# A relational graph layer: eight projected tables against sums per basis followed by the basis matrices

## What was changed

The table of projections and the stage that fills it are gone, and so is `Wrel`. The gathers take rows of `rows1` (x after the first layer) by `src`. For each group VectorE turns the edge types into four shares per edge and multiplies the selection matrices by them, so that a chunk has a 128x512 right-hand side (four bases of 128 columns). TensorE sums the group's rows per basis into a full PSUM bank, ScalarE copies the 128x512 sums to SBUF, and four 128x128 matmuls with the bases' matrices give the group's result. `residual_norm` turns x on TensorE, since no stage keeps it turned in `state` any more.

```diff
@@ -355,14 +353,6 @@
                                           ALU.mult, ALU.add))
 
                 dve.wait_ge(sem("copied"), 26 * 16)
-                for r in range(RELS):
-                    c(nc.vector.tensor_scalar(Wrel[:, r, :], Vs[:, 0, :], comp[:, r * BASES:r * BASES + 1],
-                                              None, ALU.mult))
-                    for b in range(1, BASES):
-                        j = r * BASES + b
-                        c(nc.vector.scalar_tensor_tensor(out=Wrel[:, r, :], in0=Vs[:, b, :],
-                                                         scalar=comp[:, j:j + 1], in1=Wrel[:, r, :],
-                                                         op0=ALU.mult, op1=ALU.add))
                 dve.wait_ge(sem("pe"), NL + 3)
                 nc.vector.tensor_copy(WattT[:, :], psum[:, 4, 0:P]).then_inc(sem("act"), 1)
                 dve.wait_ge(sem("pe"), NL + 4)
@@ -482,69 +472,111 @@
                 pool.dma_reset(range(sem("g0").num, sem("g3").num + 1))
             return stage_index
 
-        def gather_pass(table, list_T, weights):
+        based = [state[:, v * K * BASES * WIN:(v + 1) * K * BASES * WIN].rearrange(
+            "p (k b j) -> p k b j", b=BASES, j=WIN) for v in range(2)]
+
+        def bases_pass(table):
+
+
+            tout_f = tout[:, :, :].rearrange("p a w -> p (a w)")
+            is_type = tout_f[:, 0:K * RELS].rearrange("p (k r) -> p k r", r=RELS)
+            shares = tout_f[:, K * RELS:K * RELS * (1 + BASES)].rearrange("p (k b r) -> p k b r", b=BASES, r=RELS)
+            sums = [tout_f[:, (v + 1) * BASES * WIN:(v + 2) * BASES * WIN] for v in range(2)]
+            share = psum[:, 4, 0:K * BASES].rearrange("p (k b) -> p k b", b=BASES)
+            numbers = psum[:, 5, 0:WIN]
+            comps = comp[:, :].rearrange("p (r b) -> p b r", b=BASES)
 
             with nc.Block() as block:
-                stage_index = gather_engines(block, table, list_T, D)
+                stage_index = gather_engines(block, table, srcT, D)
 
                 @block.scalar
                 def _(act):
+                    for u in range(RING):
+                        stage_index(u, u, act)
                     with act.Fori(0, NG // RING) as it:
                         for u in range(RING):
-                            stage_index(it * RING + u, u, act)
+                            n = it * RING + u
+                            act.wait_ge(sem("slot"), n + (RING + 1))
+                            act.wait_ge(sem("proj"), n + 1)
+                            nc.scalar.activation(sums[u % 2], psum[:, u % 2, :], ACT.Copy
+                                                 ).then_inc(sem("tA"), 1)
+                            stage_index(n + RING, u, act)
 
                 @block.vector
                 def _(dve):
+                    c = Chain(dve, "dve")
+
                     def select(n, v):
+                        types = typeT[:, bass.ds(n * K, K)].unsqueeze(2).to_broadcast([P, K, RELS])
+                        a = c.mark(nc.vector.tensor_tensor(
+                            is_type, types, iota_row[:, 0:RELS].unsqueeze(1).to_broadcast([P, K, RELS]),
+                            ALU.is_equal))
+                        b = c.mark(nc.vector.tensor_tensor(
+                            sel[:, v, :, :], numbers.unsqueeze(1).to_broadcast([P, K, WIN]),
+                            dstrel[:, bass.ds(n * K, K)].unsqueeze(2).to_broadcast([P, K, WIN]), ALU.is_equal))
+                        c.need(a)
+                        c(nc.vector.tensor_tensor(
+                            shares, is_type.unsqueeze(2).to_broadcast([P, K, BASES, RELS]),
+                            comps.unsqueeze(1).to_broadcast([P, K, BASES, RELS]), ALU.mult))
+                        c(nc.vector.tensor_reduce(share, shares, axis=AX.X, op=ALU.add))
+                        c.need(b)
                         dve.wait_ge(sem("slot"), n + 3)
-                        for k in range(K):
-                            t = dstrel[:, bass.ds(n * K + k, 1)]
-                            if weights is None:
-                                ins = nc.vector.tensor_scalar(sel[:, v, k, :], iota_row[:, :], t, None,
-                                                              ALU.is_equal)
-                            else:
-                                ins = nc.vector.tensor_scalar(sel[:, v, k, :], iota_row[:, :], t,
-                                                              weights[:, bass.ds(n * K + k, 1)],
-                                                              ALU.is_equal, ALU.mult)
-                        ins.then_inc(sem("selected"), 1)
-
+                        nc.vector.tensor_tensor(
+                            based[v], sel[:, v, :, :].unsqueeze(2).to_broadcast([P, K, BASES, WIN]),
+                            share.unsqueeze(3).to_broadcast([P, K, BASES, WIN]), ALU.mult
+                        ).then_inc(sem("selected"), 1)
+
+                    c(nc.vector.tensor_copy(numbers, iota_row[:, :]))
                     nc.vector.memset(sq[:, 0:1], 0.0).then_inc(sem("added"), 2)
                     select(0, 0)
+                    before = c.n
                     with dve.Fori(0, NG // RING) as it:
+                        c.off, c.per, c.n = it * (RING * 4) + before, RING * 4, 0
                         for u in range(RING):
                             n = it * RING + u
                             select(n + 1, (u + 1) % 2)
                             b = dve.value_load(base_i[0:1, bass.ds(n, 1)], min_val=0, max_val=N)
-                            dve.wait_ge(sem("slot"), n + RING + 1)
+                            dve.wait_ge(sem("proj"), n + 3)
                             dve.wait_ge(sem("added"), n + 2)
                             win = acc[:, bass.ds(b, WIN)]
-                            nc.vector.tensor_tensor(win, win, psum[:, u % 2, 0:WIN], ALU.add
+                            nc.vector.tensor_tensor(win, win, psum[:, 2 + u % 2, 0:WIN], ALU.add
                                                     ).then_inc(sem("added"), 1)
+                        c.end()
 
                 @block.tensor
                 def _(pe):
                     pe.sem_inc(sem("slot"), RING)
+                    pe.sem_inc(sem("proj"), 2)
+                    pe.sem_inc(sem("tA"), 2)
                     with pe.Fori(0, NG // RING) as it:
                         for u in range(RING):
                             n = it * RING + u
                             pe.wait_ge(sem(f"g{u}"), it * (16 * K) + 16 * K)
                             pe.wait_ge(sem("selected"), n + 1)
+                            pe.wait_ge(sem("tA"), n + 1)
+                            for k in range(K):
+                                last = nc.tensor.matmul(
+                                    psum[:, u % 2, :], ring[:, u, k, 0:D],
+                                    based[u % 2][:, k, :, :].rearrange("p b j -> p (b j)"),
+                                    start=(k == 0), stop=(k == K - 1))
+                            last.then_inc(sem("slot"), 1)
+                            pe.wait_ge(sem("tA"), n + 3)
                             pe.wait_ge(sem("added"), n + 1)
-                            for k in range(K):
-                                last = nc.tensor.matmul(psum[:, u % 2, 0:WIN], ring[:, u, k, 0:D],
-                                                        sel[:, u % 2, k, :], start=(k == 0),
-                                                        stop=(k == K - 1))
-                            last.then_inc(sem("slot"), 1)
+                            for b in range(BASES):
+                                last = nc.tensor.matmul(psum[:, 2 + u % 2, 0:WIN], Vs[:, b, :],
+                                                        sums[u % 2][:, b * WIN:(b + 1) * WIN],
+                                                        start=(b == 0), stop=(b == BASES - 1))
+                            last.then_inc(sem("proj"), 1)
             fence()
 
         def rounds_w():
             return nc.values_load(rounds[0:1, 0:1], min_val=1, max_val=TILES)
 
-        def segment_sum(table, list_T, weights):
+        def bases_sum(table):
             start_rounds()
             with nc.Fori(0, rounds_w()):
                 round_setup(WIN, False)
-                gather_pass(table, list_T, weights)
+                bases_pass(table)
 
...
@@ -1624,7 +1656,8 @@
                         act.wait_ge(sem("rowsT"), b + 1)
                         cols = bass.ds(b * BW, BW)
                         if kind == "rel":
-                            nc.scalar.activation(xT[:, u, :], state[:, cols], ACT.Copy)
+                            act.wait_ge(sem("xTready"), b + 1)
+                            nc.scalar.activation(xT[:, u, :], pblk(2 + u), ACT.Copy)
                         if kind == "att":
                             nc.scalar.activation(xT[0:STW, u, :], state[0:STW, cols], ACT.Copy)
                         if kind == "rel":
```

(123 more changed lines are left out.)

## What the kernel has to compute

```python
# x (12500, 128) f32; src, dst, edge_type_8 (200000,); weight (4, 128, 128); w_comp (8, 4)
def _L1_gnn_ref(h, weight, w_comp, root_weight, bias, src, dst, rel_type):
    B, I, O = weight.shape
    R = w_comp.shape[0]
    W = (w_comp @ weight.reshape(B, I * O)).reshape(R, I, O)
    proj = jnp.einsum('ni,rio->nro', h, W)
    msg = proj[src, rel_type]
    agg = jax.ops.segment_sum(msg, dst, num_segments=h.shape[0])
    out = h @ root_weight + agg + bias
    return jax.nn.relu(out)
...
x = _layernorm(x + _L0_gnn_ref(...)); x = _layernorm(x + _L1_gnn_ref(...))   # then layers 2 and 3
```

## Baseline

| what | value |
|---|---|
| time, median of 3 (lowest to highest) | 12585.91 us (12578.85 to 12598.91) |
| the profiled execution: its own time, its span | 12587.45 us, 12585.6 us |
| busy in the whole span: PE, DVE, ACT, POOL | 7884.2, 6209.3, 2585.1, 5921.3 us |
| the fourth layer's gathers (`att_table`), same issue loop, 1592 of them | 1617.7 us busy, 1016 ns each; 1283.0 us idle before them, 835.1 of it until ACT wrote `idx` |
| the second layer's gathers (`rel_table`), 1568 of them, idle before them | 800.8 us; in all until ACT wrote `idx`: 306.5 us, in 56 waits |

### Profiler output for the unedited kernel

One profiled execution on the slowest core, in us unless ns is written; L12 is line 12 of the kernel. 1 busy time (PEld: TensorE's weight loads), 2 busy tenths in 40 slices (PEclk: granted clock), 3 DMA queues, 4 the chain that ended last, 5 costly groups with the idle time before them and its releaser, 6 DMA issues. The chain is left out here.

```text
span 12585.6 us, 276682 instructions
## 1 busy us (share of the span) xinstructions
PE 7884.2 (63%) x88261; PEld 6867.4 (55%) x88297; DVE 6209.3 (49%) x21526; ACT 2585.1 (21%) x7283; POOL 5921.3 (47%) x5927
## 2 busy tenths in 40 slices
PE   5858999979999974222223347777734555555555
PEld 5847888868888842222222336666633444444443
DVE  8975666646666652111111445555563444444446
ACT  3542222222222231000000111111112222222223
POOL 2324444424444414666666325555523555555552
PEclk8879999999999986555565669999966655555655
DMA  1024544435544453111111234333421111111113
GB/s 34 0 60 116 118 119 116 118 107 118 119 119 117 118 165 109 45 45 45 46 45 45 66 90 104 101 99 99 103 75 46 39 38 38 39 38 38 39 39 61
DMA packets 906850, 968.13 MB, mean 77 GB/s; under 512 B 141573, under 2 KB 801261, under 8 KB 906413
## 3 DMA queue, kind: packets, MB, share of 16 engines
q1 hardware_dynamic: 721094, 574.77, 16.3%
q0 software_dynamic: 185216, 386.21, 14.1%
q10 hardware_dynamic: 487, 6.55, 0.2%
HBM read 838.94 MB, written 134.46 MB: 77 GB/s over the span
## 5 line engine op out<-in xcount | busy, mean ns | idle before, releaser
L469 POOL DMA_INDIRECT ring<-att_table,idx x1592 | 1617.7, 1016 | 1283.0 <-ACT idx L460 835.1
L469 POOL DMA_INDIRECT ring<-rel_table,idx x1568 | 1485.8, 948 | 800.8 <-issue 494.3
L1160 PE MATMUL psum<-state,ring 128*128 128x128 bf16 x24420 | 1637.7, 221 | 229.1 <-issue 188.1
L534 PE MATMUL psum<-sel,ring 128*128 128x128 f32 x3136 | 655.2, 398 | 1650.9 <-DVE sel L503 997.7
L1160 PEld LDWEIGHTS psum<-state,ring 128*128 128x128 bf16 x24420 | 1405.9, 99 | 432.6 <-issue 328.2
L1114 DVE TENSOR_SCALAR state<-iota_row,state 128x128 f32<-128x128 f32 x5684 | 1541.0, 357 | 4.8 <-PE psum L1174 4.8
L534 PEld LDWEIGHTS psum<-sel,ring 128*128 128x128 f32 x3136 | 619.6, 305 | 1687.0 <-DVE sel L503 1021.8
L1306 POOL DMA_INDIRECT state<-hyp_table,state x980 | 947.7, 967 | 827.0 <-ACT state L1383 586.8
L1093 POOL DMA_INDIRECT ring<-gcn_table,idx x812 | 788.7, 971 | 916.2 <-ACT idx L1138 776.9
L1093 POOL DMA_INDIRECT ring<-rows,idx x812 | 787.7, 970 | 915.7 <-ACT idx L1138 776.3
L1107 DVE TENSOR_SCALAR ring<-state,iota_col 128x640 bf16<-128x640 bf16 x1628 | 566.4, 390 | 1260.8 <-DMA state<-drow 911.6
(11 more groups left out here) (404 smaller groups left out, 14022.6 us busy)
## 6 DMA issues: line engine op xcount, KB each, us to landing
state<-xparts SPq DMA_DIRECT2D x1207, 192.0 KB
state<-drow SPq DMA_DIRECT2D x814, 160.0 KB
rel_table<-tout SPq DMA_DIRECT2D x98, 512.0 KB, 2.6
state<-srow SPq DMA_DIRECT2D x393, 96.0 KB
ring<-rows SPq DMA_DIRECT2D x70, 448.0 KB
ring<-att_table,idx POOLq DMA_INDIRECT x1592
ring<-rel_table,idx POOLq DMA_INDIRECT x1568
xparts<-state SPq DMA_DIRECT2D x35, 672.0 KB, 3.6
```

What stands on the lines that cost most here:

```text
L469: pool.indirect_dma_start(out=ring[:, u, k, 0:width], out_offset=None, in_=table, in_offset=bass.IndirectOffsetOnAxis(ap=idx[:, u, k:k + 1 ...
L534: last = nc.tensor.matmul(psum[:, u % 2, 0:WIN], ring[:, u, k, 0:D], sel[:, u % 2, k, :], start=(k == 0), stop=(k == K - 1))
L1160: last = nc.tensor.matmul(rowsP[v][:, j * P:(j + 1) * P], reach[v][:, t, j * P:(j + 1) * P], xwin[v][:, t, i, :], start=(t + i == 0), stop ...
```

## On the chip

Run time stayed within half a per cent, up by 0.31%.

The changed kernel takes 12623.47 us, median of 12 runs (12607.62 to 12636.67); the kernel before took 12583.96 us beside it (12567.08 to 12603.38). The ratio is 1.0031, 95% interval 1.0022 to 1.0040: it became slower by 0.3%. The profiled execution spans 12618.7 us.

The account below looks back on a forecast made before the run. It took GpSimd's issuing of gathers to bound the gather stage, before and after the change. From 12586 us it took off 205 and 8 and added 20 and 120: 12513, say 12510 us, range 12350 to 12960.

Parts of the forecast that it names:

- What was removed: Ahead of the second layer's gathers: the projection, about 205 us, and 32 setup instructions, some 8 us, would go.
- The residual: Second layer's residual: 98 added transposes and a dependent copy per block would cost some 20 us.
- 120 us more: Second layer's gather pass: slot waits, 1.6 us per group, would grow by 0.6 us each over 196 groups.
- That GpSimd's issuing stays the bound: Second layer's gather pass: GpSimd issues a group in 10 us, TensorE needs just under that, so issuing remains the limit.
- That TensorE would get the clock: Second layer's gather pass: TensorE would run at full clock for most of the stage, after a granted 0.59 before.
- busy 8.9 us a group: Second layer's gather pass: TensorE's work per group at full clock, 15 us at the old clock of 0.59.
- VectorE's product: Second layer's gather pass: the 4096-element product would take 5.0 us per group.
- its work stayed hidden: Second layer's gather pass: all VectorE's work, 7.5 us per group, would stay hidden.
- the reason given for the longer slot waits: Second layer's gather pass: with TensorE's work grown, each slot would come free some 6 us later.
- The rival named in the forecast: Gather pass: slots late or clock partly low, 14.5 us a group, not 11.6; about 12960 us; chance of slower 0.39.

## Review

### Why the prediction failed, and on which term

The forecast was 12510 us, faster by 0.6%, and the kernel took 12623.47 us, slower by 0.3%. That lies inside the stated range, but not by the way that the forecast had given for a slower kernel.

**What was removed was sized about rightly.** The forecast took 205 us for the projection and 8 us for the setup, at 0.25 us an instruction, a figure from no row. In the traces the first gather of the second layer starts 218.6 us earlier, 196 us of it the projection. 16 us are there when the first layer's matmuls start, behind the setup, where the 32 instructions had taken 11.9 us, 0.37 us each.

**The residual was the term that failed.** The forecast added "some 20 us" for 98 transposes and a dependent copy per block, and worked that figure out from no row. It measured 131.2 us (96.0 to 227.2), and this is the main cause of the measured outcome: without it the change gains some 98 us. It is not the added work (and the copy was not even new: ScalarE made it before too, from a buffer that was ready): with the transposes and copies all kept, but reading a constant, so that no load had to be waited for, the residual took 96.4 us, and the kernel 12346.6 us against 12446.1 of the kernel before. What costs is the order. TensorE takes its work in the order of its program (in the trace it turns a block at 7054.98 us, after a wait of 11.6 us for the load, and starts the matmuls of the block before, whose inputs were ready, at 7056.52), and there the turn of block b+1, which needs the load of its x from HBM, stands ahead of the matmuls of block b. Before, the load was needed only by VectorE, a step later. Now the load stands in a ring: load, turn, matmuls of the block before, VectorE's sums and normalisation, store, and only then the next load, which stands behind the store in SyncE's program. In the trace TensorE waits 136.5 us for loads, VectorE 146.7 us for TensorE, and from one normalised block to the next it takes 15.1 us instead of 5.9. The load alone takes 4.7 us from issue to the turn's start. By the Trainium skill, page "DMA: Bandwidth & Descriptors", section "Anatomy of one DMA — SWDGE (gpsimd) path", a transfer costs about 2.0 us fixed plus its bytes over 436e3 per us, by estimate 3.1 us for the 448 KB of a block; the page gives that for transfers issued by GpSimd, this one is SyncE's, and the measured 4.7 us decides. With the turn moved behind the matmuls, nothing else, the residual took 154.5 us and the kernel was faster than the kernel before by 0.35%, 12400.6 us against 12445.95, ratio 0.9965 (0.9947 to 0.9983).

The general step that failed was to price added instructions by their durations. They were priced by work, on an engine that was not full, while the diff also gave them a new input, the load, and a place in TensorE's order.

**The gather pass came out as forecast in size, for reasons that hold only in part.** The forecast was 120 us more, 0.6 us a group taken from no row; measured were 129.9. The near match is partly luck. That GpSimd's issuing stays the bound held: a gather takes 948 ns before and after, 1.25 us apart. That TensorE would get the clock held mostly: the granted clock was 0.86 to 0.88 with TensorE about 73% busy, where it had been 0.59 at 29%, so by estimate it had the upper of its two levels, 1.2 and 2.4 GHz, for about three quarters of the time. It was busy 8.9 us a group, as forecast. VectorE's product took 4.42 us (forecast 5.0), and its work stayed hidden: with a quarter of the product the pass did not change. But the reason given for the longer slot waits, that TensorE's longer work frees slots some 6 us later, carries little: with a quarter of the columns the pass fell by only 19 to 26 us. The index write behind ScalarE's copy accounts for about 22 us (from the first to the last start of the gathers the pass took about 2353 us, and 2332 with the indices written ahead of the copy), and a quarter of the columns, a quarter of the product and the indices first, all together, for 46 of the 96 us by which that stretch is longer. The end of the pass adds some 26 us: the last sum comes 35.2 us after the last gather's start, before 9.3 us. Taking away TensorE's wait for ScalarE's copy moved the pass by 12 us at most, and with the old code reading the small table of node rows instead of the table of projections it took 2266.5 us, 118 to 125 us under the new code, so the table is not the cause. About 50 us of the pass stay unexplained.

**The rival named in the forecast**, groups of 14.5 us with 12960 us in all, did not come about: a group costs 12.3 us, before 11.7. The kernel ended on the slower side by another way, in a stage that the forecast had passed over in one clause.

The sum with the measured terms: 12586 - 219 + 130 + 131 - 9 = 12619 us, the span of the trace.

### What to carry to other kernels

When a value stops being kept and is made anew from a load, ask which engine now waits for that load and what stands behind the wait in that engine's order; the price is the ring that it closes (15 us a block here instead of 6), not the new instructions' time. Work that needs a fresh load belongs behind the work that is ready. An engine that waits much need not be one that sets the time: of the sizes and waits taken away one at a time in the gather pass, none moved it by more than 26 us.

### What the runs showed of the hardware that was not expected

In both gather passes an engine that waits for TensorE often starts long after the last matmul's record has ended. After, a group's sixteen records start at 6012.20 and last 7.03 us, and ScalarE, which waits for that group's semaphore and for that of older products already done, copies at 6026.17, where for the group before it came 0.1 us behind the last matmul (timelines of TensorE, then of ScalarE, after):

```profile
6003.41 7.03 PE L558 MATMUL psum<-state,ring 128*128 128x512 f32 x16
...
6012.20 7.03 PE L558 MATMUL psum<-state,ring 128*128 128x512 f32 x16
```

```profile
6010.56 0.60 ACT L501 ACTIVATE tout<-psum 128x512 f32<-128x512 f32 x1 [8.10 <-PE psum L558]
...
6026.17 0.60 ACT L501 ACTIVATE tout<-psum 128x512 f32<-128x512 f32 x1 [14.91 <-remote]
```

Seven us pass for which the profile names only "remote". From 5000 to 6800 us after, 66 of 148 copies start more than 1 us behind the last record of their group, 373 us in all and 8.4 us at most. That bears on the ring of slots: of GpSimd's 293 us of waits for indices in that stretch, 261 stand behind such a copy. ScalarE's waits that end in "remote", in which TensorE's working time is counted too, add up to 859.8 us after, and to 1479.3 us before the change:

```profile
ACT tout L501 <- remote: 859.8, 61, 16.4
```

```profile
ACT idx L460 <- remote: 1479.3, 79, 33.5
```

They were there with a quarter of the columns too (1312.1 us). What causes them, and whether the slots would come free sooner without them, was not tried. By the Trainium skill, page "Perfetto Trace Analysis", section "Tensor Engine Instruction (MATMUL, LD_WEIGHTS)", a matmul's start in the profile is that of its operand prefetch and its end an estimate, so part of the gap may lie in the record; no run here separates the two.

Ninety-eight more transposes, with ScalarE's copies behind them, cost nothing measurable (96.4 against 96.6 us on the same chip) once they depended on nothing that came late.
